# Turning an expert block's rows and products in column halves, by products with the identity, and asking for weights one step earlier

**Trace summary.** One profiled execution on the slowest core, in us unless ns is written; L12 is line 12 of the kernel. 1 busy time (PEld: TensorE's weight loads), 2 busy tenths in 40 slices (PEclk: granted clock), 3 DMA queues, 4 the chain that ended last, 5 costly groups with the idle time before them and its releaser, 6 DMA issues. The chain is left out here.

```text
span 1401.8 us, 33101 instructions
## 1 busy us (share of the span) xinstructions
PE 1274.4 (91%) x9062; PEld 922.6 (66%) x9062; DVE 912.6 (65%) x2392; ACT 754.6 (54%) x1930; POOL 492.8 (35%) x549
## 2 busy tenths in 40 slices
PE   4999979999999999999568898889988899999998
PEld 3887655544545454455355676777766899999997
DVE  7888846554555555555447778777776677676666
ACT  2434545554555555555145788877875444444443
POOL 1012443323333333231677766777541101111110
PEclk9899999999999999999868999999998999999999
DMA  4013214666666655652433122121210000000000
GB/s 113 0 48 112 72 43 142 185 195 184 200 179 199 183 149 160 190 165 79 134 120 93 52 69 70 59 61 56 75 53 9 16 16 16 15 15 15 0 8 16
DMA packets 99463, 125.00 MB, mean 89 GB/s; under 512 B 28595, under 2 KB 84371, under 8 KB 99347
## 3 DMA queue, kind: packets, MB, share of 16 engines
q1 hardware_dynamic: 62339, 59.05, 14.7%
q0 software_dynamic: 13968, 43.53, 10.6%
q10 hardware_dynamic: 23040, 20.98, 4.7%
HBM read 95.58 MB, written 27.95 MB: 88 GB/s over the span
## 5 line engine op out<-in xcount | busy, mean ns | idle before, releaser
L768 POOL DMA_INDIRECT xg<-n_rows,idx x160 | 152.7, 955 | 299.5 <-PE ps L1406 198.8
L1315 PE MATMUL ps<-wgu,xT 128*64 x640 | 225.8, 476 | 2.0 <-DVE wguB L2233 2.0
L1315 PE MATMUL ps<-wguB,xT 128*64 128x352 f32 x640 | 225.8, 476 | 0.0
L1315 PE MATMUL ps<-wdn,hT 88*64 (+1 forms) x768 | 196.0, 381 | 5.0 <-ACT hT L1149 2.4
L1193 ACT ACTIVATE pD<-ps,nmx 128x333 f32<-128x333 f32 x256 | 139.3, 547 | 78.0 <-DVE nmx L2420 68.3
L2420 DVE TENSOR_REDUCE nmx<-ps 128x1 f32<-128x333 f32 x256 | 126.4, 498 | 82.4 <-PE ps L1315 81.4
L1315 PEld LDWEIGHTS ps<-wdn,hT 88*64 88x64 f32 (+1 forms) x768 | 110.8, 145 | 86.3 <-issue 48.0
L1680 PE MATMUL ps<-ident,pD 128*128 128x128 f32 x768 | 134.9, 287 | 35.9 <-DVE pT L2426 33.5
L1315 PE MATMUL ps<-wdnB,hT 88*64 88x256 f32 x640 | 165.1, 380 | 0.0
L2240 DVE TENSOR_SCALAR wS<-xg 64x1 f32 x320 | 47.2, 148 | 170.7 <-issue 165.2
L797 POOL DMA_INDIRECT yg<-y_rows,slotG x128 | 123.6, 965 | 79.6 <-DMA y_rows<-yC 26.2
(11 more groups left out here) (324 smaller groups left out, 3347.7 us busy)
## 6 DMA issues: line engine op xcount, KB each, us to landing
wgu<-in_wgu SPq DMA_DIRECT2D x64, 352.0 KB
y_rows<-yC ACTq DMA_DIRECT2D x160, 128.0 KB
wdn<-in_wdn SPq DMA_DIRECT2D x64, 176.0 KB
xg<-n_rows,idx POOLq DMA_INDIRECT x160
kraw<-in_kD SPq DMA_DIRECT2D x8, 308.0 KB, 2.8
x<-in_x SPq DMA_DIRECT2D x4, 512.0 KB, 4.8
n_rows<-nB SPq DMA_DIRECT2D x4, 512.0 KB, 3.9
yg<-y_rows,slotG POOLq DMA_INDIRECT x128, 2.7
```

The lines of the kernel that those rows point to most:

```text
L768: pool.indirect_dma_start(out=xg[:, b % XS, :], out_offset=None, in_=n1_rows, in_offset=bass.IndirectOffsetOnAxis(ap=idx[:, b:b + 1], axis ...
L1315: return pe.matmul(o, lhsT, rhs, start=start, stop=stop, **kw)
```

**Timings so far.**

| | before |
|---|---|
| median of 3 runs | 1401.26 us (1395.57 to 1402.66) |
| profiled execution: its time, its span | 1403.58 us, 1401.8 us |
| TensorE busy | 1274.4 us, 91% of the span |
| VectorE busy | 912.6 us, 65% |
| ScalarE busy | 754.6 us, 54% |
| GpSimd busy | 492.8 us, 35% |
| mean granted clock of TensorE | 0.966 of full speed |

**Task.**

```python
def _mlp(x, gw, uw, dw):
    return jax.nn.silu(x @ gw.T) * (x @ uw.T) @ dw.T
x = hidden_states.reshape(B * S, H)
rw = _route(x, gate_w, gate_bias)
expert_out = jax.vmap(lambda gw_, uw_, dw_: _mlp(x, gw_, uw_, dw_))(Wg, Wu, Wd)
routed = jnp.einsum('eth,te->th', expert_out, rw)
shared = _mlp(x, Sg, Su, Sd)
out = (routed + shared).reshape(B, S, H)

x = x + jnp.tanh(g_xattn[0]) * _L0_xattn_ref(ctx_2048, _layernorm(x), mask_BxS2_ik0, L0_xattn_b)
x = x + jnp.tanh(g_ffn[0]) * _L0_ffn_ref(_layernorm(x), ...)
x = x + jnp.tanh(g_xattn[1]) * _L1_xattn_ref(_layernorm(x), ctx_2048, ...)
x = x + jnp.tanh(g_ffn[1]) * _L1_ffn_ref(_layernorm(x), ...)
```

**Modification.** The turns of `xg` and `hC` are no longer transposes of 128 columns but products with the identity, each in two column halves of the array (`halves_of`). SyncE asks for the next expert's weights as soon as their place is free, and waits for the landing of the load before it only afterwards. VectorE and ScalarE read their tables for two blocks at a time (`GROUP = 2`), while the order of their work block by block stays that of `GROUP = 1`; `c_group` of TensorE becomes `c_step`.

```diff
--- before.py
+++ after.py
@@ -56,7 +56,7 @@
 HGROUPS = (NHALF + P - 1) // P
 HR_SHIFT = 6
 COPY_AHEAD = 2
-GROUP = 1
+GROUP = 2
 ROWS = T + P
 RW = D + E0
 YB = TOPK
@@ -585,7 +585,7 @@
                 load_expert(q, q)
 
 
-            for q in range(WSLOT):
+            for q in range(WSLOT - 1):
                 sp.wait_ge(w_ld[q], 32)
                 sp.sem_inc(w_ready, 1)
             sp.wait_ge(b_er, 1)
@@ -594,8 +594,11 @@
                     done = sp.value_load(done_row[0:1, bass.ds((i - 1) * WSLOT + q, 1)], min_val=NEARLY, max_val=NEARLY + NBLK)
                     sp.wait_ge(c_dn, done)
                     load_expert(i * WSLOT + q, q)
-                    sp.wait_ge(w_ld[q], 32 * i + 32)
+                    last = (q - 1) % WSLOT
+                    sp.wait_ge(w_ld[last], 32 * i if q == 0 else 32 * i + 32)
                     sp.sem_inc(w_ready, 1)
+            sp.wait_ge(w_ld[WSLOT - 1], 32 * E0 // WSLOT)
+            sp.sem_inc(w_ready, 1)
 
 
             sp.wait_ge(b_idx, 1)
@@ -1117,21 +1120,16 @@
 
                 if inside(j):
                     second = table(act, slot_row[:, HALVES - 1, :], j, GROUP, NSH, NSH + WSLOT - 1)
-                    for a in range(GROUP):
+                for a in range(GROUP):
+                    if inside(j + a):
                         c_gate(j + a, n + a)
-                if inside(j - GROUP):
-                    c_y_out(j - GROUP, i, n - GROUP)
-                for a in range(GROUP):
-                    c_copy_xT(j + 2 + a, n + a)
-                if inside(j - GROUP):
-                    for a in range(1, GROUP):
-                        c_y_out(j - GROUP + a, i, n - GROUP + a)
-                if inside(j):
-                    for a in range(GROUP):
+                    if inside(j + a - 1):
+                        c_y_out(j + a - 1, i, n + a - 1)
+                    c_copy_xT(j + a + 2, n + a)
+                    if inside(j + a):
                         second_dn(second[a], i, n + a)
-                if inside(j - GROUP):
-                    for a in range(GROUP):
-                        store_y(j - GROUP + a, n - GROUP + a)
+                    if inside(j + a - 1):
+                        store_y(j + a - 1, n + a - 1)
 
             act.wait_ge(s_gu, 2 * NEARLY)
             c_copy_xT(0, 0)
@@ -1401,11 +1399,6 @@
             pe.wait_ge(a_od, NT)
             pe.wait_ge(a_pT, 2 * NT)
 
-            def transpose_rows(slot, bank, at=0):
-                for c in range(DC):
-                    last = pe.transpose(ps[:, bank, at + c * P:at + (c + 1) * P], xg[:, slot, c * P:(c + 1) * P], ident[:])
-                return last
-
             def transpose_h(slot, bank, at=0):
                 for c in range(2):
                     last = pe.transpose(ps[0:IC, bank, at + c * P:at + (c + 1) * P], hC[:, slot, c * IC:(c + 1) * IC], ident[:])
@@ -1512,12 +1505,19 @@
                 if j < NRUN:
                     slots[j] = pe.value_load(slot_row[0:1, 0, j:j + 1], min_val=NSH, max_val=NSH + WSLOT - 1)
 
+            def halves_of(dst, src, width):
+
+                for c in range(2):
+                    for cols in (FIRST, slice(HR, width)):
+                        last = mm(ps[cols, dst, c * P:(c + 1) * P], src[:, c * width + cols.start:c * width + cols.stop], ident[:], True, True, skip_group_check=True)
+                return last
+
             def c_transpose(b):
                 if b >= NRUN:
                     return
                 pe.wait_ge(c_g[b % XS], 16 * (b // XS + 1))
                 after(pe, c_xT, b - 1)
-                transpose_rows(b % XS, b % 2).then_inc(c_tx, 1)
+                halves_of(b % 2, xg[:, b % XS, :], P).then_inc(c_tx, 1)
 
             def c_up(j):
                 n = j
@@ -1545,24 +1545,19 @@
 
                 pe.wait_ge(c_h, m + 1)
                 after(pe, c_hT, m - 1)
-                transpose_h(m % 2, 4 + m % 2).then_inc(c_th, 1)
-
-            def c_group(j):
-
-                blocks_of = range(j, j + GROUP)
+                halves_of(4 + m % 2, hC[:, m % 2, :], IC).then_inc(c_th, 1)
+
+            def c_step(j):
+
                 if j < NRUN:
-                    for b in blocks_of:
-                        if b > 0:
-                            c_up(b)
-                        load_slot(b + 2)
+                    if j > 0:
+                        c_up(j)
+                    load_slot(j + 2)
                 if j > 0:
-                    for b in blocks_of:
-                        c_down(b - GROUP)
+                    c_down(j - 1)
                 if j < NRUN:
-                    for b in blocks_of:
-                        c_transpose(b + 2)
-                    for b in blocks_of:
-                        c_transpose_h(b)
+                    c_transpose(j + 2)
+                    c_transpose_h(j)
 
             pe.wait_ge(b_idx, 1)
             for j in range(2):
@@ -1578,8 +1573,8 @@
             s_down(last_early, last_early % 2)
             pe.wait_ge(s_hT, NEARLY)
             pe.wait_ge(s_y, NEARLY)
-            for j in range(0, NRUN + GROUP, GROUP):
-                c_group(j)
+            for j in range(NRUN + 1):
+                c_step(j)
 
             def l_up(n, f):
                 if n == 0:
@@ -2253,20 +2248,19 @@
 
             def c_group(j, i, n):
 
-                experts = table(dve, exp_row, HALVES * j, GROUP * HALVES, 1, E0)
+                if inside(j):
+                    experts = table(dve, exp_row, HALVES * j, GROUP * HALVES, 1, E0)
                 if inside(j + COPY_AHEAD):
                     second = table(dve, slot_row[:, HALVES - 1, :], j + COPY_AHEAD, GROUP, NSH, NSH + WSLOT - 1)
                 for a in range(GROUP):
-                    c_weights(experts[HALVES * a:HALVES * (a + 1)], j + a, i, n + a)
-                for a in range(GROUP):
-                    c_product(j + a, n + a)
-                if inside(j + COPY_AHEAD):
-                    for a in range(GROUP):
+                    if inside(j + a):
+                        c_weights(experts[HALVES * a:HALVES * (a + 1)], j + a, i, n + a)
+                        c_product(j + a, n + a)
+                    if inside(j + a + COPY_AHEAD):
                         dve.wait_ge(c_gu, j + a + 1)
                         second_gu(second[a], i, n + a + COPY_AHEAD)
-                for a in range(GROUP):
                     c_copy_hT(j + a, n + a)
-                if isinstance(j, int) and 2 <= j < 2 + 2 * ZERO_PIECES and j % 2 == 0:
+                if isinstance(j, int) and 2 <= j < 2 + 2 * ZERO_PIECES:
                     clear(j // 2 - 1)
 
             def clear(n):
```

**Estimate beforehand.** The prediction took TensorE to bound the expert stage; longer turns added 29 us over 160 blocks, three things gave back 20 us, leaving +9 us. It forecast 1408 us, range 1385 to 1442 us.

**Effect.** The kernel now needs 12.1% more time.

| | before | after |
|---|---|---|
| median of 10 runs | 1401.28 us (1395.03 to 1405.42) | 1569.09 us (1565.18 to 1577.76) |
| ratio | | 1.1213, 95% interval 1.1185 to 1.1241 |
| span of the profiled execution | 1401.8 us | 1562.3 us |
| mean granted clock | 0.966 | 0.976 |

The change made the kernel 168 us slower. The page of the kernel after, its first part: share of the span and instructions of each engine.

The account below looks back on a forecast made before the run.

Parts of the forecast that it names:

- 29 us of longer turns: Expert stage on TensorE: turns as products take 0.86 us against 0.68 us, adding 0.18 us a block over 160 blocks.
- TensorE bounds the stage: Expert stage from 400 to 500 us: TensorE 99% busy, 35.2 blocks of 20 records, 2.84 us each.
- every turn takes two passes with its column halves side by side: Four turns a block of the expert stage: two passes each, halves run like up and down, 0.86 us in all.
- the standstills at the edges of transposes go away altogether: Between down and the next up: the 0.25 us a block that present turns lose at their edges disappears.
- three things give back 20 us: Expert stage: longer x turns hiding late hC, register loads for two blocks, and earlier weights together take off 20 us.
- Earlier weights and tables read for two blocks: Earlier weights can remove 10 us of first-half idle; loads for two blocks may cost less than twice one block's.
- Longer turns of the rows that hide a late product: Longer x turns hide some of hC's lateness, from VectorE idling about 1.04 us for register loads; no separate size.
- The feared opposite: Register loads for two blocks cost twice 1.04 us and stall TensorE at every second block, near 1450 us.
- The strongest way to the other side: Disturbed blocks run at the good ones' 2.84 us and hidden waits pay for the longer turns, near 1388 us.

**Why the prediction was wrong.**

It forecast 1408 us, within 1385 to 1442 us; the kernel took 1569 us. (Its sum, 29 us of longer turns less 20 us given back, ends at 1410 us; the 2 us less in the forecast have no term.) The main cause: an expert's inner size of 176 is turned in chunks of 88 columns, and the change cuts these into 64 and 24. A product of 24 columns did not run beside one of 64, and each change from one width to the other left TensorE standing for 0.12 us. The turn of the product (`hC` to `hT`) takes 1.33 us a block in place of 0.31 us, with TensorE at full clock and 99.9% busy. With that turn alone put back to transposes the kernel took 1425.2 us; with its second half merely widened to 40 columns, which is more work, 1432.8 us; with 32 columns 1573.7 us.

Point by point:

- **That TensorE bounds the stage**, at 2.84 us a block, was right, and so was counting blocks by their records. After the change it was the only limit between 400 and 500 us: 3.86 us a block, and 1.02 us over 160 blocks are 163 of the 168 us.
- **That every turn takes two passes with its column halves side by side, 8 x 0.107 = 0.86 us a block,** is the step that failed, and it failed for the product alone. The rows (128 columns, 64 and 64) took the 0.44 us that this gives. The product (64 and 24) ran one half after the other: 4 x 0.213 = 0.85 us of passes and 4 changes of 0.12 us, 1.33 us in all. That is 0.90 us above the 0.43 us that the prediction gave to it, 144 us over 160 blocks. With the same four products ordered 64, 64, 24, 24, which saves two of the four changes, the kernel took 1531.6 us: 37.5 us less, 0.117 us for one change. The prediction took up and down as its pattern, whose halves are both of 64 columns, and never wrote down that the second half of the product's chunks has 24. With equal halves in the product's turn the kernel took 1435.7 us: that is the kernel whose sum the prediction worked out, and its +29 us before give-backs compares with +34 us measured. That the two are so near is in part luck: a block without a late product grew by 0.14 us and not 0.18 us (2.79 us between the up passes at 522.68 and 525.47 us before, 2.93 us in that kernel), and the other 11 us or so came from blocks at which TensorE then waited for the product.
- **That the standstills at the edges of transposes go away altogether** held only in the kernels where both turns run in halves of over 32 columns. With the rows in halves and the product transposed, the standstill between down and the rows was gone, but one stood between the rows and the product, and the eight records of the rows took 0.44 us where two transposes took 0.28 us. This turn alone cost 24 us (1425.2 us against 1401.2 us with both turns as transposes). In the changed kernel four standstills stand inside and behind the product's turn where there were two around the transposes.
- **That three things give back 20 us** was wrong as well; it was the smaller error. *Earlier weights and tables read for two blocks:* with both turns transposed and the rest of the change in place the kernel took 1401.2 us against 1401.5 us, ratio 0.9989 (0.9977 to 1.0001). A pair of blocks costs VectorE one wait of 1.12 us for its tables instead of two of 1.04 us, and the gathers' wait for weights between 200 and 400 us fell from 33.3 to 4.3 us; but TensorE had waited for rows for only 2.9 us there. *Longer turns of the rows that hide a late product:* with the rows turned in halves and the product transposed, TensorE's waits for the product from 300 to 600 us were 10.3 us, against 8.8 us in the kernel before. In the changed kernel itself TensorE's idle time from 200 to 500 us did fall, from 8.4 to 2.0 us, so the three things together can have given back some 6 us there at most; and a TensorE that takes longer for a block also waits less for the others. The feared opposite, a table read of twice the length that stalls TensorE near 1450 us, did not come either.
- **The strongest way to the other side**, undisturbed blocks everywhere and 1388 us, did not come. With only the tables and the weights changed, TensorE was busy for 98.64 us from 300 to 400 us, against 95.95 us before, and the kernel's time stayed. The range was built from the sizes of terms that the prediction had; the separate running and the changes of width were not among them, so it could not cover them.

The standstill itself could be seen before the change: a down pass begins at 524.57 us and takes 0.22 us, and the transposes of 128 columns begin at 524.88 us, 0.10 us later than they could, with nearly the same again between the transposes and the next up. It belongs to the width and not to the transposing, as another place of the same trace shows, where the transposes follow eight products whose stationary operand has 128 columns:

```profile
197.66 1.89 PE L1315 MATMUL ps<-wdn,hT 88*128 88x256 f32 x8
199.38 0.60 PE L1406 MATMUL ps<-ident,xg 128*128 128x128 f32 x4
199.82 0.60 PE L1411 MATMUL ps<-ident,hC 128*88 128x128 f32 x4
```

The eight take 1.72 us, 0.215 us each, and the transposes start right behind them and take 0.11 us each: no standstill, at the same full clock.

The Trainium skill, page "TensorEngine Tiling (Array Packing)", section "Key Properties", says that a change of tiling mode drains TensorE while different tiles of one mode work in parallel; by that rule, the step from halves of 64 columns to a whole of 128 is such a change, and the trace agrees, with 0.10 us for it. Its section "When to Use Tiling" gives 64 columns as tiling by two and 32 columns as tiling by four. If a width between them counts as the larger one and a width below as 32, a half of 24 or 32 columns is in another mode than its neighbour of 64, and one of 40 is not: the runs agree, 1573.7 us with 32 columns and 1432.8 us with 40. That the array is partitioned in this way is the page's account; the runs show the bound between 32 and 40 columns, the loss of the side-by-side running and the 0.117 us for each change.

The same page, section "Gotcha 2: Feature Incompatibilities", lists the transpose mode for float32 as excluded by column tiling. No run here tries the two together; the trace shows what turning by products costs instead. A transpose leaves one record, and two of them behind a change of width take 0.28 us, while a turn by products leaves two records for each product. That is the second, smaller price of the change, paid also by the rows: even halves that run side by side need 0.44 us for a turn, 0.16 us more than the transposes, and the saved standstills don't bring it in (1435.7 us with both turns in halves of 64, against 1401.5 us).

**What to carry to other kernels.**

Before splitting a product into column parts, write down the width of every part, the last one too, and keep all parts of one stretch above 32 columns (a stretch with all parts at or below 32 was not tried). If the remainder falls at 32 or below, pad it: 16 surplus columns saved 136 us here. Then ask whether to split at all: the two turns as plain transposes stayed 32 us faster than the padded form (1401.2 against 1432.8 us). Where a change across that bound cannot be avoided, order the work by width: two changes fewer a block were worth 37.5 us. And an engine that shows 99.9% busy can stand still for a third of a turn: count starts per block, not the busy share.

**What the runs showed of the hardware.**

- Two float32 products of 128 moving columns with stationary parts of 64 and 64, or of 64 and 40 columns, run side by side: four such products take 0.44 us. With 64 and 24 they run one after the other, each with 0.12 us of standstill behind it, 1.33 us for four, and with 64 and 32 it is 1.34 us (0.117 us for one change of width, from the kernel with the four ordered 64, 64, 24, 24).
- The first up pass behind a transpose, or behind a product of 24 columns, takes 0.35 us to the next start (525.47 to 525.82 us before, 503.74 to 504.09 us after), and behind products in halves of 64 it takes 0.29 us (522.83 to 523.12 us). So a change of width costs another 0.06 us in the pass behind it.
- VectorE's table reads are two loads for each group of blocks. For one block they bring two values and one, and take 0.54 and 0.52 us; for two blocks they bring four values and two, and take 0.34 and 0.74 us (medians from 400 to 600 us, kernel before and kernel with both turns transposed). Twice the values hardly changed the sum, 1.06 and 1.08 us.
